# First attention of a 12-stage block: halo maxima of two head pairs shared, two normalisations moved late, and the maxima split by GpSimd

## The chip, the cores and the metric

The kernel runs on all 8 cores of one Trainium2 chip, with no traffic between the cores. The metric is the device time in microseconds of the slowest core. TensorE is called PE here, VectorE DVE, ScalarE ACT, GpSimd POOL and SyncE SP.

## The reference

The reference chains four residual blocks on an input x of 2 x 1024 tokens with 128 features: a softmax attention over all 1024 keys (16 heads of 8), a mixture of 8 experts (top 2), a bucketed attention with its MLP, and the same mixture again. What the change touches is the first one:

```python
q, k, v = (qkv[0] * scale, qkv[1], qkv[2])
attn = jnp.einsum('bhnd,bhmd->bhnm', q, k)
attn = jax.nn.softmax(attn, axis=-1)
out = jnp.einsum('bhnm,bhmd->bhnd', attn, v)
...
x = x + _L0_attn_a_ref(_layernorm(x, axis=-1), ...)
x = x + _L0_ffn_ref(_layernorm(x, axis=-1), ...)      # experts' weights w1, w2: 8 x 512 x 128 each
```

## The kernel before, in words

Each core has 256 own queries and 64 halo queries (needed by the bucketed attention later) against 1024 keys. The 16 heads are 8 pairs; the heads of a pair lie in the two halves of the PE's rows (`head_rows(j)`). Scores must be exact to float32 level, so q and k are held as bfloat16 parts stacked in `QA` and `KA`. Two further rows of each stack carry the negated row maximum of the scores, so that the matmul that makes the scores takes the maximum off by itself and ACT only has to do the exponential.

For that the maxima of a pair p have to be known before its scores. They cost five items ("max", p, c): c = 0 to 3 are the own queries (two tiles, two key halves, both heads), c = 4 the 64 halo queries of both heads. For each, PE writes 128 x 1024 scores into two of the four banks in `MB` (two slots in turn, `slot_free` waits for the slot), and DVE reduces them to two columns (`L973`). In c = 4 the two heads share a bank, and the code makes the second pair of matmuls wait for the first (`halo_first`, L1228). After c = 4 DVE's `split_max` joins the two key halves (minimum of the negated maxima, L944 and L945) and splits the result into two bfloat16 parts `mparts` (L947). ("turn", p) on PE turns the parts into rows (L1241, L1242), and ACT and DVE copy one head's rows each into `QA` (L799, L983). PE's scores of pair p wait for both copies.

The main loop goes over 8 pairs and 5 units each. In a unit PE makes the scores of two banks (L1284), ACT turns them into exponentials (L825), and behind the scores PE does the unit's extras from the table `SCHEDULE`: maxima of the next pairs, the turn of the next pair, four ("pv", k) of the pair group before (values, L1264), and ("norm", q): the transposed output of four heads, which DVE divides by the sums (`head_norm`, L955 and L960). The norm items run through the same two slots as the maxima. Row "odd" of the table has one norm in pairs 3 and 5, row "last" one in pair 7. `MAIN` is the flat list, and PE, DVE and ACT each walk it in order.

POOL meanwhile waits for the constants `later`, adds a bias to X, and splits the weights of experts 0 to 5 into high and low parts (`split_weights`): 4 pieces per expert, each a cast and a subtraction (L702, L704). Weights come through two buffers `WR`; SP issues the load of expert e once the pieces of expert e - 2 are done:

```python
if e >= 2:
    sp.wait_ge(S("w_low"), 4 * (e - 1))
sp.dma_start(WR[e % 2][:, :, :], dram["ffn_w"][e])
```

Experts 6 and 7 are split by DVE. Those of 6 stand in DVE's list straight behind the norm of pair 7 (L354, L356; it waits for the load of expert 6), and ahead of the last normalisation of the attention (L991, L995), on which the transposes back (L1307), the projection and the first mixture wait. `keep_warm` (L333) is dummy matmuls between PE's real ones.

## Time and profile before

| what | us |
|---|---|
| median of 2 runs | 200.39 (200.26 to 200.53) |
| the profiled execution | 200.31 |
| its span (slowest core) | 198.4 |
| DVE busy / PE busy / ACT busy / POOL busy | 141.0 / 182.7 / 127.0 / 51.9 |
| L973, the maxima's reductions, 40 of them | 47.6 |
| main loop, from the turn copy of pair 1 to the last normalisation | 36.1 to 93.9 |

The span is from the first to the last instruction of core 2; 1.9 us of the execution's time lie outside it. Busy shares are sums over stages with different limits, so the page says little about this change; what counts is the order in time within the attention, where the copy L983 of each turn marks the border between pairs.

### The profile page before, as it was taken

To read this page: it belongs to the slowest core of one execution; us is meant where nothing else is said; L and a number is where in the kernel's file an instruction comes from. 1 tells how busy PE (TensorE), PEld (TensorE's weight loads), DVE (VectorE), ACT (ScalarE), POOL (GpSimd) and SP (SyncE) were. 2 spreads that over 40 slices of the span, in tenths; PEclk is the share of its full clock that TensorE was granted. 3 is DMA by queue.
4 is the path that set the end of the run, shared out by engine and by line. 5 is a ranking of instruction groups with operands and counts; after the bars stand their busy time and mean duration, and the time that the engine had idled before them with its cause. 6 is when DMAs were issued, how large, how long until landed. Compare 5 with 4: busy or idle time off the path is not lost.

```text
span 198.4 us, 4149 instructions; the slowest of 8 cores (195.0 to 198.4 us)
## 1 busy us (share of the span) xinstructions
PE 182.7 (92%) x1583; PEld 113.4 (57%) x1583; DVE 141.0 (71%) x296; ACT 127.0 (64%) x262; POOL 51.9 (26%) x90
## 2 busy tenths in 40 slices
PE   7498988988989889999999999999999899999994
PEld 2343352423222232234589899975777565989993
DVE  3725997969898998650477889964988413776992
ACT  2116776968877786894559668832487372778751
POOL 0400000000699999200102004503150041200440
PEclk9759999999999999999999999999999999999999
DMA  6800112215714443300000640000000000006000
GB/s 123 217 23 0 50 57 69 71 63 167 288 29 111 156 129 111 110 3 0 0 5 1 163 103 3 2 0 0 3 0 5 0 3 0 0 10 207 0 0 26
DMA packets 5134, 11.44 MB, mean 58 GB/s; under 512 B 412, under 2 KB 3316, under 8 KB 4760
## 3 DMA queue, kind: packets, MB, share of 16 engines
q1 hardware_dynamic: 5116, 11.20, 19.3%
q8 instruction: 12, 0.20, 0.4%
q14 instruction: 6, 0.05, 0.1%
HBM read 10.53 MB, written 0.67 MB: 56 GB/s over the span
## 4 chain that ended last, share of the span: by engine, by line
PE 72%; DVE 13%; ACT 5%; issue 4%; DMA 3%; POOL 1%; SPq 0%; DVEq 0%; ACTq 0%
PE ps L401 13%; PE ps L383 12%; DVE mx L973 8%; PE ps L1264 7%; PE ps L333 4%; PE ps L1284 4%; DMA first<-in_first 3%; PE ps L1228 3%; PE ps L1351 3%; PE ps L1360 2%; PE ps L1162 2%; PE ps L1219 2%; PE ps L1094 2%; PE ps L1374 1%; PE ps L461 1%
## 5 line engine op out<-in xcount | busy, mean ns | idle before, releaser
L973 DVE TENSOR_REDUCE mx<-ps 128x2 f32<-128x1024 f32 x40 | 47.6, 1220 | 3.9 <-PE ps L1219 2.0
L825 ACT ACTIVATE EX<-ps 128x512 f32<-128x512 f32 x80 | 44.1, 595 | 8.8 <-PE ps L1284 7.7
L477 ACT ACTIVATE G<-ps,later 128x320 f32<-128x320 f32 (+1 forms) x64 | 27.5, 497 | 11.7 <-PE ps L383 11.1
L523 DVE TENSOR_TENSOR GL<-G,GH 128x640 fp32r<-128x640 f32 (+1 forms) x32 | 26.3, 833 | 2.6 <-ACT GH L486 1.1
L1264 PE MATMUL ps<-EX,Vs 128*9 128x320 f32 x256 | 22.5, 434 | 0.7 <-ACT KA L786 0.7
L333 PE MATMUL ps<-warmth 128*128 128x512 bf16 x72 | 21.1, 407 | 1.2 <-DVE warmth L912 1.2
L383 PE MATMUL ps<-XH,WH 128*128 128x320 f32 (+1 forms) x64 | 19.3, 301 | 0.0
L383 PE MATMUL ps<-XH,WL 128*128 128x320 f32 (+1 forms) x64 | 18.9, 296 | 0.0
L383 PE MATMUL ps<-XL,WH 128*128 128x320 f32 (+1 forms) x64 | 18.9, 296 | 0.0
L628 POOL TENSOR_TENSOR acc<-acc,yw 128x320 f32<-128x320 f32 (+1 forms) x12 | 9.9, 823 | 32.7 <-DVE yw L531 31.9
L401 PE MATMUL ps<-GH,WH 128*128 128x320 f32 (+1 forms) x64 | 18.2, 299 | 0.0
L704 POOL TENSOR_TENSOR WL<-WR,WH 128x256 fp32r<-128x256 f32 x24 | 17.4, 726 | 1.9
L401 PE MATMUL ps<-GH,WL 128*128 128x320 f32 (+1 forms) x64 | 17.9, 294 | 0.0
L328 POOL TENSOR_TENSOR rstd<-rstd,mhalf 128x3 f32<-128x3 f32 (+2 forms) x7 | 6.2, 889 | 42.6 <-DVE rstd L323 42.6
L1284 PE MATMUL ps<-QA,KA 50*128 50x64 bf16 (+1 forms) x256 | 15.7, 232 | 0.5 <-issue 0.2
L1284 PEld LDWEIGHTS ps<-QA,KA 50*128 50x128 bf16 x256 | 6.9, 94 | 13.7 <-ACT EX L825 10.8
L1219 PE MATMUL ps<-KA,QA 50*128 50x512 bf16 x64 | 12.3, 384 | 2.1 <-DVE mx L973 1.2
L401 PE MATMUL ps<-GL,WH 128*128 128x320 f32 (+1 forms) x64 | 14.0, 299 | 0.0
L486 ACT ACTIVATE GH<-G 128x640 fp32r<-128x640 f32 (+1 forms) x18 | 12.3, 686 | 0.6
L333 PEld LDWEIGHTS ps<-warmth 128*128 128x128 bf16 x72 | 6.8, 104 | 10.2 <-issue 4.3
L401 PEld LDWEIGHTS ps<-GH,WH 128*128 128x128 f32 x64 | 12.1, 189 | 1.0 <-issue 0.5
L383 PEld LDWEIGHTS ps<-XH,WH 128*128 128x128 f32 x64 | 12.1, 189 | 0.1
(202 smaller groups left out, 317.3 us busy)
## 6 DMA issues: line engine op xcount, KB each, us to landing
WR<-in_ffn_w SPq DMA_DIRECT2D x8, 512.0 KB, 3.6
CB<-m_combs SPq DMA_DIRECT2D x1, 1280.0 KB, 8.3
later<-in_later SPq DMA_DIRECT2D x1, 1117.0 KB, 5.0
CB<-m_combs SPq DMA_DIRECT2D x1, 1024.0 KB, 6.1
selects<-in_selects SPq DMA_DIRECT2D x1, 576.0 KB, 8.3
X<-in_x SPq DMA_DIRECT2D x2, 256.0 KB, 3.3
kst<-partk SPq DMA_DIRECT2D x3, 128.0 KB
KA<-kst SPq DMA_DIRECT2D x2, 192.0 KB
```

The source lines that it names most:

```text
L333: nc.tensor.matmul(ps[:, bank, :], warmth[:, 0:P], warmth[:, :], start=True, stop=True)
L383: ins = nc.tensor.matmul(ps[:, UB[f], 0:n], a[:, e, 0, w], x[:, 0:n], start=(k == 0), stop=(k == 2))
L401: return nc.tensor.matmul(y, a[:, e, 1, f * P:(f + 1) * P], g[e % 2][:, f, 0:n], start=(f == 0 and k == 0), stop=(f == FC - 1 and k == 2))
L477: nc.scalar.activation(G[e % 2][:, f, 0:n], ps[:, UB[f], 0:n], ACT.Gelu, bias=b1e[:, e, f:f + 1]).then_inc(S("gelu_out"), 1)
L486: nc.scalar.activation(GH[e % 2][:, f:f + 2, 0:n], G[e % 2][:, f:f + 2, 0:n], ACT.Copy)\
L523: nc.vector.tensor_tensor(GL[e % 2][:, f, 0:n], G[e % 2][:, f, 0:n], GH[e % 2][:, f, 0:n], ALU.subtract)\
L704: nc.gpsimd.tensor_tensor(wl, raw, wh, ALU.subtract).then_inc(S("w_low"), 1)
L825: nc.scalar.activation(to, s, ACT.Exp).then_inc(S("exp_done"), 1)
L973: nc.vector.tensor_reduce(to, ps[:, bank:bank + 2, :], AX, ALU.max, negate=True).then_inc(S("max_done"), 1)
L1219: nc.tensor.matmul(ps[:, bank + j, :], QA[head_rows(j), p, at:at + P], KA[head_rows(j), p, half], start=True, stop=True).then_inc(S(f"max_ ...
L1264: last = nc.tensor.matmul(ps[32 * h:32 * h + D + 1, OB, 0:TQ], Vs[:, k, 4 * q + h, :], EX[(2 * q + h // 2) % 3][:, k, h % 2, :], start=(k ...
L1284: ins = nc.tensor.matmul(ps[:, SB[(2 * f + j) % 3], i * n:i * n + n], KA[head_rows(j), p, s * P:(s + 1) * P], QA[head_rows(j), p, at:at + ...
```

## The change

Pairs 0 and 1 keep their own halo item. From pair 2 on an even pair p has two halo items, c = 4 and 5, one per key half; each holds the halo queries of pairs p and p + 1 (partitions 0 to 63 and 64 to 127) and both heads (one bank each), with no wait between its matmuls; the odd pair has none. So an even pair has six items, an odd one four, and the number stays 40. The schedule moves the items accordingly; norms 0 and 1 move from pairs 3 and 5 to pair 6 (row "late"). DVE only joins the key halves (`join_max`, one instruction); the split into two bfloat16 parts is done by POOL (`split_max`, two instructions with a wait between), in this order: the splits of pairs 0 to 3 ahead of the wait for `later`, pair 4's behind the bias, then 4 pieces of weights, pair 5's, 4 pieces, pair 6's, 4 pieces, pair 7's, and then the 12 pieces that are left.

```diff
--- before.py
+++ after.py
@@ -48,7 +48,7 @@
 HEAD_ROWS = 64
 BEFORE_MAX = 4
 MAX_PARTS = 2
-SPLITS = 3
+SPLITS = 2
 USED_ROWS = NR * D + MAX_PARTS
 
 
@@ -90,33 +90,41 @@
 SCHEDULE = dict(
     first=([("v", 0), ("max", 1, 2)], [("qstack", 2)], [("max", 1, 3), ("kstack", 2, 0), ("max", 1, 4), ("kstack", 2, 1)],
            [("max", 2, 0), ("kstack", 3, 0)], [("turn", 1), ("max", 2, 1), ("v", 1), ("max", 2, 2)]),
-    second=([("qstack", 3), ("max", 1, 3)], [("max", 1, 4), ("kstack", 3, 1)], [("pv", 0), ("max", 2, 0), ("pv", 1)],
-            [("pv", 2), ("max", 2, 1)], [("turn", 1), ("pv", 3), ("max", 2, 2)]),
-    odd=([("max", 1, 3)], [("max", 1, 4)], [("max", 2, 0), ("pv", 0)], [("norm",), ("pv", 1)],
-         [("pv", 2), ("turn", 1), ("max", 2, 1), ("pv", 3), ("max", 2, 2)]),
-    even=([("pv", 4), ("max", 1, 3)], [("max", 1, 4)], [("max", 2, 0), ("pv", 5)], [("pv", 6)],
+    second=([("qstack", 3), ("max", 1, 3)], [("kstack", 3, 1), ("max", 1, 4)], [("pv", 0), ("max", 1, 5), ("pv", 1)],
+            [("pv", 2), ("max", 2, 0)], [("turn", 1), ("pv", 3), ("max", 2, 1)]),
+    odd=([("max", 1, 3)], [("max", 1, 4)], [("max", 1, 5), ("pv", 0)], [("max", 2, 0), ("pv", 1)],
+         [("pv", 2), ("turn", 1), ("pv", 3), ("max", 2, 1)]),
+    even=([("pv", 4), ("max", 1, 2)], [("max", 1, 3)], [("max", 2, 0), ("pv", 5)], [("pv", 6)],
           [("turn", 1), ("max", 2, 1), ("pv", 7), ("max", 2, 2)]),
-    last=([("norm",), ("warm", 1)], [("warm", 3)], [("warm", 1), ("pv", 0)], [("pv", 1)],
+    late=([("pv", 4), ("max", 1, 2)], [("max", 1, 3)], [("pv", 5), ("norm", 0)], [("pv", 6)],
+          [("turn", 1), ("norm", 1), ("pv", 7), ("warm", 1)]),
+    last=([("norm", 2), ("warm", 1)], [("warm", 3)], [("warm", 1), ("pv", 0)], [("pv", 1)],
           [("pv", 2), ("pv", 3), ("pv", 4), ("pv", 5)]))
 TURNED_AT, VALUES_OUT_AT = (4, 0), (4, 1)
 
 
+def last_max(p):
+
+    return 4 if p < 2 else 3 if p % 2 else 5
+
+
+def columns_of_max(p):
+
+    return 5 if p < 2 else 4 if p % 2 else 6
+
+
 def extras(p, u):
 
-    row = "first" if p == 0 else "second" if p == 1 else "last" if p == PAIRS - 1 else "odd" if p % 2 else "even"
+    row = {0: "first", 1: "second", PAIRS - 2: "late", PAIRS - 1: "last"}.get(p, "odd" if p % 2 else "even")
     todo = []
     for kind, *of in SCHEDULE[row][u]:
         if kind in ("max", "turn") and p + of[0] >= PAIRS:
             continue
         if kind in ("max", "turn"):
             of = [p + of[0]] + of[1:]
-        if kind == "norm":
-            of = [(p - 3) // 2]
         if kind == "pv":
             of = [p // 2 if p % 2 else p // 2 - 1, of[0]]
         todo.append((kind, *of))
-    if (p, u) == (PAIRS - 2, UNITS - 1):
-        todo.append(("warm", 3))
     return todo
 
 
@@ -213,9 +221,9 @@
                 selects, c5 = packed("selects", SELECTS, BF16, early)
                 SEL = {k: v.rearrange("p (s m) -> p s m", s=3) for k, v in c5.items()}
             EX.append(sb("EX2", [P, STEPS, 2, TQ], F32, one))
-            mx = sb("mx", [P, 2, 2, 5], F32, one)
-            mf = sb("mf", [P, 2, 5], F32, one)
-            mparts = sb("mparts", [P, 2, 5, MAX_PARTS], BF16, one)
+            mx = sb("mx", [P, 2, 2, 6], F32, one)
+            mf = sb("mf", [P, 2, 6], F32, one)
+            mparts = sb("mparts", [P, 2, 6, MAX_PARTS], BF16, one)
         with ExitStack() as two:
             XH = sb("XH", [P, TQ], F32R, two)
             XL = sb("XL", [P, TQ], F32R, two)
@@ -691,27 +699,48 @@
             g.wait_ge(S("consts_set"), 2)
             norm_power(g, 0, 4, 1, rstd)
             norm_power(g, 4, 8, 2, rstd)
-            nc.gpsimd.memset(Vs[:, :, :, D:D + 1], 1.0).then_inc(S("vs_set"), 1)
-
-            def split_weights(e):
-
-                g.wait_ge(S(f"w_in{e % 2}"), 16 * (e // 2 + 1))
-                for i in range(4):
-                    c = (slice(None), i // 2, slice(256 * (i % 2), 256 * (i % 2) + 256))
-                    wh, wl, raw = WH[:, e][c], WL[:, e][c], WR[e % 2][c]
-                    nc.gpsimd.tensor_copy(wh, raw).then_inc(S("w_high"), 1)
-                    g.wait_ge(S("w_high"), 4 * e + i + 1)
-                    nc.gpsimd.tensor_tensor(wl, raw, wh, ALU.subtract).then_inc(S("w_low"), 1)
-
+            nc.gpsimd.memset(Vs[:, :, :, D:D + 1], 1.0).then_inc(S("consts_set"), 1)
+
+            def split_max(p):
+
+                n = columns_of_max(p)
+                m, parts, done = mf[:, p % 2, 0:n], mparts[:, p % 2, 0:n], S("max_split")
+                g.wait_ge(S("max_joined"), p + 1)
+                if p >= 2:
+                    g.wait_ge(S("turned"), p - p % 2)
+                nc.gpsimd.tensor_copy(parts[:, :, 0], m).then_inc(done, 1)
+                g.wait_ge(done, SPLITS * p + 1)
+                nc.gpsimd.tensor_tensor(parts[:, :, 1], m, parts[:, :, 0], ALU.subtract).then_inc(done, 1)
+
+            def split_weights(e, i):
+
+                if i == 0:
+                    g.wait_ge(S(f"w_in{e % 2}"), 16 * (e // 2 + 1))
+                c = (slice(None), i // 2, slice(256 * (i % 2), 256 * (i % 2) + 256))
+                wh, wl, raw = WH[:, e][c], WL[:, e][c], WR[e % 2][c]
+                nc.gpsimd.tensor_copy(wh, raw).then_inc(S("w_high"), 1)
+                g.wait_ge(S("w_high"), 4 * e + i + 1)
+                nc.gpsimd.tensor_tensor(wl, raw, wh, ALU.subtract).then_inc(S("w_low"), 1)
+
+            def split_some(lo, hi):
+
+                for k in range(lo, hi):
+                    split_weights(k // 4, k % 4)
+
+            for p in range(ON_CHIP):
+                split_max(p)
             g.wait_ge(S("later_in"), 16)
-            g.wait_ge(S("vs_set"), 1)
+            g.wait_ge(S("consts_set"), 3)
 
             nc.gpsimd.tensor_tensor(hbk[:, :], colb[:, BKC:BKC + 1], hm[:, 0:1], ALU.mult).then_inc(S("hbk_set"), 1)
             nc.gpsimd.tensor_scalar(hbv[:, :], bvb, hm[:, 1:2], None, ALU.mult).then_inc(S("hbv_set"), 1)
             for t, n in ((0, P), (1, P), (2, BK)):
                 nc.gpsimd.tensor_tensor(X[0:n, t, :], X[0:n, t, :], bpa[0:n, :], ALU.add).then_inc(S("x_biased"), 1)
-            for e in range(E - LATE_EXPERTS):
-                split_weights(e)
+            for p in range(ON_CHIP, PAIRS):
+                split_max(p)
+                if p < PAIRS - 1:
+                    split_some(4 * (p - ON_CHIP), 4 * (p - ON_CHIP) + 4)
+            split_some(4 * (PAIRS - 1 - ON_CHIP), 4 * (E - LATE_EXPERTS))
             norm_power(g, 0, 3, RSTD_AT["n0"] + 1, rstd)
             nc.gpsimd.memset(L[:, :, :], 0.0).then_inc(S("l_clear"), 1)
             mix0.gpsimd(g)
@@ -787,7 +816,7 @@
                                      bias=onecol[:, 0:1]).then_inc(S("ka_out"), 1)
 
             def v_out(i):
-                act.wait_ge(S("vs_set"), 1)
+                act.wait_ge(S("consts_set"), 3)
                 act.wait_ge(S("a_v"), i + 1)
                 nc.scalar.activation(Vs[:, 4 * i:4 * i + 4, :, 0:D].rearrange("p m h d -> p (m h) d"),
                                      ps[:, OB, :].rearrange("p (m d) -> p m d", d=D), ACT.Copy).then_inc(S("v_out"), 1)
@@ -934,17 +963,13 @@
             ve.wait_ge(S("k_ready"), 1)
             nc.vector.tensor_copy(partk[:, 0, 0:512], ps[:, 0, :]).then_inc(S("k_copied0"), 1)
 
-            def split_max(p):
-
-                m, parts, done = mf[:, p % 2, :], mparts[:, p % 2], S("max_split")
-                halves_of = mx[:, p % 2, 0, :], mx[:, p % 2, 1, :]
-                ve.wait_ge(S("max_done"), max_number(p, 4))
+            def join_max(p):
+
+                n = columns_of_max(p)
+                ve.wait_ge(S("max_done"), max_number(p, last_max(p)))
                 if p >= 2:
-                    ve.wait_ge(S("turned"), p - 1)
-                nc.vector.tensor_tensor(m, *halves_of, ALU.min).then_inc(done, 1)
-                nc.vector.tensor_tensor(parts[:, :, 0], *halves_of, ALU.min).then_inc(done, 1)
-                ve.wait_ge(done, SPLITS * p + 2)
-                nc.vector.tensor_tensor(parts[:, :, 1], m, parts[:, :, 0], ALU.subtract).then_inc(done, 1)
+                    ve.wait_ge(S("max_split"), SPLITS * (p - 1))
+                nc.vector.tensor_tensor(mf[:, p % 2, 0:n], mx[:, p % 2, 0, 0:n], mx[:, p % 2, 1, 0:n], ALU.min).then_inc(S("max_joined"), 1)
 
             def head_norm(q, bank):
 
@@ -969,10 +994,10 @@
                     seen += 1
                     for j in range(2):
                         ve.wait_ge(S(f"max_full{j}"), seen)
-                    to = mx[:, p % 2, c % 2, c - c % 2:c - c % 2 + 2] if c < 4 else mx[:, p % 2, :, 4]
+                    to = mx[:, p % 2, :, 4] if p < 2 and c == 4 else mx[:, p % 2, c % 2, c - c % 2:c - c % 2 + 2]
                     nc.vector.tensor_reduce(to, ps[:, bank:bank + 2, :], AX, ALU.max, negate=True).then_inc(S("max_done"), 1)
-                    if c == 4:
-                        split_max(p)
+                    if c == last_max(p):
+                        join_max(p)
                 if item[0] == "qstack":
                     p = item[1]
                     ve.wait_ge(S("q_stacked"), p)
@@ -1211,8 +1236,19 @@
                     if p == ON_CHIP:
                         pe.wait_ge(S("rows_in"), 4 * 16)
                         pe.wait_ge(S("stacks_in"), STACKS_IN)
+                if (p, c) in ((2, 4), (2, 5)):
+                    pe.wait_ge(S("ka_out"), c + 1)
+                    pe.wait_ge(S("qa_out"), 3)
                 slot_free(("max", p, c))
-                if c < 4:
+                if c >= 4 and p >= 2:
+                    half = slice(512 * (c - 4), 512 * (c - 4) + 512)
+                    for i in range(2):
+                        for j in range(2):
+                            last = nc.tensor.matmul(ps[BK * i:BK * i + BK, bank + j, :], QA[head_rows(j), p + i, 0:BK],
+                                                    KA[head_rows(j), p + i, half], start=True, stop=True)
+                            if i:
+                                last.then_inc(S(f"max_full{j}"), 1)
+                elif c < 4:
                     at = OWN_AT + P * (c // 2)
                     half = slice(512 * (c % 2), 512 * (c % 2) + 512)
                     for j in range(2):
@@ -1239,8 +1275,8 @@
                     for t in range(2):
                         at = OWN_AT + P * t
                         nc.tensor.matmul(ps[max_rows(j), bank, at:at + P], mparts[:, p % 2, 2 * t + j, :], identb, start=True, stop=True)
-                    last = nc.tensor.matmul(ps[max_rows(j), bank, 0:BK], mparts[:, p % 2, 4, :],
-                                            identb[:, HEAD_ROWS * j:HEAD_ROWS * j + BK], start=True, stop=True)
+                    halo, at = (mparts[:, p % 2, 4, :], BK * j) if p < 2 else (mparts[:, 0, 4 + j, :], BK * (p % 2))
+                    last = nc.tensor.matmul(ps[max_rows(j), bank, 0:BK], halo, identb[:, at:at + BK], start=True, stop=True)
                 last.then_inc(S("turned"), 1)
 
             def do_norm(q):
```

POOL, before: the bias and the start of the weights' pieces, with no maxima among them (`X` is the residual input, `WR` a raw weight buffer, `WH` and `WL` its two parts).

```order
L712 TENSOR_TENSOR X<-X,later 128x128 x2
L712 TENSOR_TENSOR X<-X,later 64x128
L702 CAST WH<-WR 128x256
L704 TENSOR_TENSOR WL<-WR,WH 128x256
L702 CAST WH<-WR 128x256
L704 TENSOR_TENSOR WL<-WR,WH 128x256
```

In the change the same engine, from pair 6's split to pair 7's (`mf` the joined maxima, `mparts` their parts):

```order
L711 CAST mparts<-mf 128x6
L713 TENSOR_TENSOR mparts<-mf,mparts 128x6
L721 CAST WH<-WR 128x256
L723 TENSOR_TENSOR WL<-WR,WH 128x256
L721 CAST WH<-WR 128x256
L723 TENSOR_TENSOR WL<-WR,WH 128x256
L721 CAST WH<-WR 128x256
L723 TENSOR_TENSOR WL<-WR,WH 128x256
L721 CAST WH<-WR 128x256
L723 TENSOR_TENSOR WL<-WR,WH 128x256
L711 CAST mparts<-mf 128x4
L713 TENSOR_TENSOR mparts<-mf,mparts 128x4
```

Pieces 9 to 12 now stand between two splits, and pieces 13 to 24 behind pair 7's.

DVE in the middle of the loop, before, from the turn copy of pair 3 to that of pair 4:

```order
L983 CAST QA<-ps 2x320
L973 TENSOR_REDUCE mx<-ps 128x2 x4
L944 TENSOR_TENSOR mf<-mx 128x5
L945 TENSOR_TENSOR mparts<-mx 128x5
L947 TENSOR_TENSOR mparts<-mf,mparts 128x5
L973 TENSOR_REDUCE mx<-ps 128x2
L955 RECIPROCAL rs<-ps 128x2x4
L955 RECIPROCAL rs<-ps 64x4
L960 TENSOR_TENSOR HN<-ps,rs 128x2x32
L960 TENSOR_TENSOR HN<-ps,rs 64x32
L983 CAST QA<-ps 2x320
```

In the change, from the turn copy of pair 3 to that of pair 5:

```order
L1008 CAST QA<-ps 2x320
L998 TENSOR_REDUCE mx<-ps 128x2 x5
L972 TENSOR_TENSOR mf<-mx 128x6
L998 TENSOR_REDUCE mx<-ps 128x2
L1008 CAST QA<-ps 2x320
L998 TENSOR_REDUCE mx<-ps 128x2 x3
L972 TENSOR_TENSOR mf<-mx 128x4
L998 TENSOR_REDUCE mx<-ps 128x2
L1008 CAST QA<-ps 2x320
```

Between two turns there were five reductions, three small instructions and in odd pairs a norm; now there are six reductions and one small instruction in an odd pair, four and one in an even pair.

DVE at the end of the loop, before, behind the last reduction:

```order
L944 TENSOR_TENSOR mf<-mx 128x5
L945 TENSOR_TENSOR mparts<-mx 128x5
L947 TENSOR_TENSOR mparts<-mf,mparts 128x5
L983 CAST QA<-ps 2x320
L955 RECIPROCAL rs<-ps 128x2x4
L955 RECIPROCAL rs<-ps 64x4
L960 TENSOR_TENSOR HN<-ps,rs 128x2x32
L960 TENSOR_TENSOR HN<-ps,rs 64x32
L354 CAST WH<-WR 128x512
L356 TENSOR_TENSOR WL<-WR,WH 128x512
```

In the change, from the turn copy of pair 7 on:

```order
L1008 CAST QA<-ps 2x320
L980 RECIPROCAL rs<-ps 128x2x4
L980 RECIPROCAL rs<-ps 64x4
L985 TENSOR_TENSOR HN<-ps,rs 128x2x32
L985 TENSOR_TENSOR HN<-ps,rs 64x32
L980 RECIPROCAL rs<-ps 128x2x4
L980 RECIPROCAL rs<-ps 64x4
L985 TENSOR_TENSOR HN<-ps,rs 128x2x32
L985 TENSOR_TENSOR HN<-ps,rs 64x32
L362 CAST WH<-WR 128x512
L364 TENSOR_TENSOR WL<-WR,WH 128x512
```

Two norms stand there instead of one, and expert 6's halves are where they were, behind the norm of pair 7.

## Rows read from the trace of the kernel before

**Rows 1.** The page: the chain that ended last, by engine.

```profile
PE 72%; DVE 13%; ACT 5%; issue 4%; DMA 3%; POOL 1%; SPq 0%; DVEq 0%; ACTq 0%
```

**Rows 2.** DVE in order of time: start, length, [idle before it, who ended it].

```profile
46.40 0.50 DVE L983 CAST QA<-ps 2x320 bf16<-2x320 f32 x1
52.96 0.50 DVE L983 CAST QA<-ps 2x320 bf16<-2x320 f32 x1 [0.46 <-PE ps L1242]
53.48 4.73 DVE L973 TENSOR_REDUCE mx<-ps 128x2 f32<-128x1024 f32 x4
58.25 0.33 DVE L944 TENSOR_TENSOR mf<-mx 128x5 f32<-128x5 f32 x1
58.86 1.21 DVE L973 TENSOR_REDUCE mx<-ps 128x2 f32<-128x1024 f32 x1
61.14 0.50 DVE L983 CAST QA<-ps 2x320 bf16<-2x320 f32 x1 [0.61 <-PE ps L1242]
68.28 0.50 DVE L983 CAST QA<-ps 2x320 bf16<-2x320 f32 x1 [0.16 <-PE ps L1242]
76.56 0.50 DVE L983 CAST QA<-ps 2x320 bf16<-2x320 f32 x1 [0.28 <-PE ps L1242]
83.58 0.50 DVE L983 CAST QA<-ps 2x320 bf16<-2x320 f32 x1 [0.86 <-PE ps L1242]
```

**Rows 3.** All runs of DVE's third split instruction (ns, least/median/most).

```profile
L947 DVE TENSOR_TENSOR mparts<-mf,mparts x8: 169/208/709, 25.5 to 82.1; 128x5 bf16<-128x5 f32 x8
```

**Rows 4.** PE around one halo item of pair 5, in order of time.

```profile
64.08 0.40 PE L1228 MATMUL ps<-KA,QA 50*64 50x512 bf16 x2 [0.26 <-DVE mx L973]
64.66 0.40 PE L1228 MATMUL ps<-KA,QA 50*64 50x512 bf16 x2 [0.18 <-PE ps L1228]
65.00 0.39 PE L1284 MATMUL ps<-QA,KA 50*128 50x256 bf16 x4
```

**Rows 5.** Groups by line: busy us, mean ns, idle before.

```profile
L825 ACT ACTIVATE EX<-ps 128x512 f32<-128x512 f32 x80 | 44.1, 595 | 8.9 <-PE ps L1284 7.9
L799 ACT ACTIVATE QA<-ps 2x320 bf16<-2x320 f32 x8 | 3.4, 427 | 1.7 <-PE ps L1242 1.6
```

**Rows 6.** POOL in order of time; 24 pieces from 56.22 on.

```profile
54.25 0.19 POOL L709 TENSOR_TENSOR hbk<-later 128x1 f32<-128x1 f32 x1 [45.43 <-DMA later<-in_later]
56.22 0.39 POOL L702 CAST WH<-WR 128x256 fp32r<-128x256 f32 x1
82.64 0.40 POOL L702 CAST WH<-WR 128x256 fp32r<-128x256 f32 x1
```

**Rows 7.** The page's DMA issues: KB each, median us to landing.

```profile
WR<-in_ffn_w SPq DMA_DIRECT2D x8, 512.0 KB, 3.6
```

**Rows 8.** DVE's expert 6 and what follows it, in order of time.

```profile
86.18 0.41 DVE L354 CAST WH<-WR 128x512 fp32r<-128x512 f32 x1
87.69 0.69 DVE L356 TENSOR_TENSOR WL<-WR,WH 128x512 fp32r<-128x512 f32 x1
93.90 0.43 DVE L991 RECIPROCAL rs<-ps 128x4 f32<-128x4 f32 x3 [5.52 <-PE ps L1302]
```

**Rows 9.** The chain that ended last, in order of time, pieces between 94 and 101.

```profile
94.47 0.33 PE ps L1307
97.53 0.61 PE ps L433 x3
98.14 0.75 PE ps L333 x3
98.89 0.81 PE ps L439 x6
100.27 0.82 PE ps L444 x6
```

**Rows 10.** PE at the start in order of time; granted clock in tenths, 40 slices.

```profile
7.87 0.44 PE L1081 MATMUL ps<-first,XN 128*128 128x128 f32 x2 [2.04 <-DMA first<-in_first]
PEclk9759999999999999999999999999999999999999
```

## The prediction

> **What bounds the attention now.** I read the page's chain first: PE holds 72% of it, DVE 13% [rows 1]. That says that both engines take turns, so I went to DVE's order of time, with the turn copy L983 as the border between pairs [rows 2]. The copies stand at 46.40, 52.96, 61.14, 68.28, 76.56 and 83.58 us, so the pairs that lead to the turns of 3 to 7 take 6.56, 8.18, 7.14, 8.28 and 7.02. The long ones are odd and hold a norm. In the odd one shown DVE is the limit: the copy (0.52 to the next start), four reductions in 4.73, a split that keeps the reduction behind it waiting from 58.25 to 58.86, a reduction of 1.21, 0.61 idle for the turn, and a norm, to which the rest up to 61.14 is left: 0.46. In the even ones DVE's idle is small too, but PE has a full queue: one halo item waits 0.26 for DVE and then holds PE from 64.08 to 65.00, with a pause of 0.18 between its halves [rows 4]. ACT is next: 44.1 / 80 = 0.55 per exponential, so ten of them, a turn copy of 0.43 and in even pairs another copy like it come to 6.4 a pair [rows 5].
>
> POOL is far from any limit until the loop's end: it waits for the constants until 54.25, then does 24 pieces, the first at 56.22, the last at 82.64, that is 26.42 / 23 = 1.15 each [rows 6]. A load of weights takes 3.6 [rows 7]. DVE's part of expert 6 runs from 86.18 to 88.38, then DVE idles 5.52 until the last values are there, at 93.90 [rows 8]. Those 5.52 us are the cover on which this change draws.
>
> **The change, part by part.**
>
> *Splits off DVE.* Three small instructions, 0.61 from the first's start to the next reduction's [rows 2], become one; the third alone took 0.17 to 0.71 [rows 3]. The join is L944 again, 0.33 in that row; with its gap I take 0.25.
>
> *Odd pairs, to the turns of 4 and 6.* DVE now does six reductions: 0.52 + 5 x 1.18 + 0.25 + 1.19 = 7.9. POOL's two small instructions have to be done under the last reduction. Their price is bounded from below by POOL's instruction on one column, 0.19, from above by its cast of 256 columns, 0.39 [rows 6]: 0.4 to 0.8 for two, and 0.46 taken, since six columns lie near one; with some 0.1 for each of two hand-overs, and the turn's matmuls, DVE waits 0 to 0.3. So 7.9 to 8.2 against 8.18 and 8.28. I take 7.9: 0.3 and 0.4 gained. The same two instructions in the even pairs have slack in front of the turn.
>
> *Even pairs, to the turns of 3, 5 and 7.* The halo item is gone from them, and DVE has four reductions (5.5 with all else). On PE 0.92 + 0.26 fall away: 7.14 - 1.18 = 5.96. That is below ACT's 6.4, so ACT is late next: 6.56, 7.14 and 7.02 become 6.4 each, gains of 0.15, 0.75 and 0.6. The ends of this term: nothing, if PE's order holds ACT up as before, and 1.18 each where ACT overlaps better.
>
> *The halo items themselves* keep their number of matmuls, four per 128 x 1024 scores; without the pause each takes under 0.92. In odd pairs, where DVE is the limit, that is worth nothing.
>
> *Pairs 0 and 1*: the same items in nearly the same order, the limit there being stacks and PE; 0, between +0.3 (POOL's split of pair 0 under no cover) and -0.3.
>
> *Norms 0 and 1* move to pair 6. Their DVE work, 0.46 each as above, falls where DVE has only three reductions and a join left; their transposes take PE some 0.6 each, as the three small matmuls of L433 [rows 9], one of the two ahead of the turn. Both are within the 6.4.
>
> So the turn copy of pair 6 comes 0.15 + 0.3 + 0.75 + 0.4 = 1.6 earlier, at 75.0, and the last values 2.2 earlier: the normalisation L991 could start at 91.7.
>
> *POOL's pieces.* This is where the gain goes. Pair 4's split stands behind the constants and the bias (56.2) and its maxima come at about 59, so that costs nothing. But POOL then waits for pair 5's, 6's and 7's maxima in turn, with four pieces (4.6) in each gap of 6.4 to 8. For pair 7: behind the turn of pair 6 PE does values, the pair's item 1, scores, values, item 2, scores, item 3. If all three were ready at once, three reductions would end at 75.0 + 0.52 + 3.55 = 79.1; for PE's other items between them I add 0.6, an estimate, as DVE will wait for the first. That is 79.65; join 79.9, POOL's split 80.5. Only twelve pieces are done by then; before, that piece number was reached at 70. SP issues the load of expert 6 when piece 20 is done: 80.5 + 8 x 1.15 = 89.7, where it was 56.22 + 20 x 1.15 = 79.2. It lands at 89.7 + 3.6 = 93.3. DVE, in order, waits for it behind the norm of pair 7, splits for 2.2 [rows 8] and is free at 95.5. Queued behind it is L991, and for L991 wait the transposes back L1307 [rows 9], the projection, POOL's power and the whole mixture. So **L991 starts at 95.5 instead of 93.9: +1.6**, a stall of 3.8 that eats the 2.2 and more. POOL itself ends its pieces at 94.3, before L991, so its next work is not late. DVE is slower beside a busy POOL, by the split instruction that took 0.17 to 0.71 [rows 3]; 0 to 0.5 for expert 6's first half, taken as 0. The Trainium skill's page "GPSIMD Engine Reference", section "1. Specifications", says that the two engines share SBUF interfaces and contend when a DVE instruction has two SBUF inputs. By it the join, which has two, would be as slow as the instruction removed (0.7 at worst) and each pair's gain smaller by 0.4.
>
> *The clock.* PE has nothing between the last residual, which would end at about 92.3, and L1307 at 95.5 + 0.56 = 96.1: 3.8 idle, and no `keep_warm` in it. The only such pause in the trace is 2.04, at the start; within it and the thin work behind it the granted clock fell from 2.4 to 1.2 GHz, and was at a half for a whole slice of 5 us [rows 10]. If it falls here, the PE pieces on the chain behind, 0.33 + 0.61 + 0.75 + 0.81 + 0.82 = 3.3 [rows 9], up to double. I take half of that, **+1.5**, as the fall may come late or be made up; the ends are 0 and 3.3, plus some 1 to 2 if it reaches into the mixture, which PE bounds. The Trainium skill's page "TensorE: Matmul & The Clock Gate", section "Why this matters for your kernels", has the rule that idle gaps between bursts of matmuls put the clock back to half; a gap like this one breaks it, the trace's start agrees with it, and no gap inside the loop does.
>
> **Sum.** Against the profiled execution, 200.31 (the median of the runs is 200.39, 0.08 above): -2.2 + 3.8 + 1.5 = +3.1, so 203.4.
>
> **The rivals.**
>
> 1. *The wait is there, the clock holds*: +1.6, 202.0. For it: core 2's clock is full through every short gap behind 20 us. Against it: the one pause shown is half as long and cost the clock. Chance 0.25.
>
> 2. *The attention gains more than the stall, faster than before.* L991 would come at the turn copy of pair 6 + 20.5, against 93.9 now, so the copy would have to be before 73.4, which is 3.2 earlier than 76.56. Between 46.40 and 76.56 DVE loses five splits at 0.61 - 0.25, two norms at 0.46, 2.7 in all, and has 0.46 + 0.61 + 0.16 + 0.28 = 1.5 of idle ahead of the turn copies [rows 2]; if all of both went, the copy would come 4.2 earlier, L991 at 92.9, and the time would be 199.3. Against it: an odd pair with six reductions takes 7.9 with no idle at all. Chance 0.10.
>
> 3. *The clock stays at a half into the mixture*, where PE is full: +1.6 + 3.3 + 1.5 = +6.4, and with less of each, 204.5 to 206.7. It decides from the point where the low stretch outlasts 101 us. Chance 0.15.
>
> 4. *The covers are as meant*: expert 6 arrives in time, since POOL is at its maxima earlier than I count, and only the gain of 2.2 stands: 198.2. It needs pair 7's split 3.8 earlier, at 76.7, just behind the turn of pair 6. Chance 0.05.
>
> The forecast has 0.45.
>
> **The numbers.** The predicted time is the forecast's, 203.4. The cases give 198.2, 199.3, 202.0, 203.4 and some 205.5. The range of 8 in 10 leaves out rivals 2 and 4 in part and the end of rival 3: 199.9 to 205.3. A measurement of this kernel can tell 2% from no change, that is 196.4 and 204.4. Faster by over 2%: only an end of rival 4 below what I can find, 0.02. Slower by over 2%: most of rival 3 and the upper end of the forecast, 0.18. Within: 0.80.
>
> **What would show it.** Odd pairs of about 7.9 and even pairs of about 6.4 between turn copies. POOL's four pieces with a pause behind them in pairs 4 to 6, and 12 in a row to about 94. DVE's cast of expert 6 behind an idle of some 5, released by the load, and L991 at once behind it rather than behind PE. PE idle for over 3 us before the transposes back, with the granted clock below one there. It is wrong if expert 6's cast starts before 90, if L991 still waits for PE, or if the turn copy of pair 6 lies before 73.4.

## The result and the profile after

The changed kernel takes **203.5 us** (median; 202.13 to 206.39) against 200.69 for the kernel before, measured beside it. The ratio is 1.0126, with a 95% interval of 1.009 to 1.0161: slower by 1.3%, certain in its sign and inside the 2% band of no change. The forecast was 203.4. Of some kernels below, most runs fell in a state in which the granted clock was held down in the mixtures on most cores (107 to 114 us from there to the end instead of 97.4), so of those only the intervals of the attention in front of them are used, which ran at the full clock.

The profiled execution took 203.34, its slowest core being 7. Its page begins so, with the chain that ended last by engine and the granted clock in 40 slices, which answer to [rows 1, 10]:

```profile
span 201.5 us, 4147 instructions; the slowest of 8 cores (199.0 to 201.5 us)
PEclk9859999999999999998599999999999999999999
PE 63%; DVE 16%; POOL 6%; ACT 4%; DMA 4%; issue 4%; SPq 0%; DVEq 0%; ACTq 0%
```

POOL's share of the chain went from 1% to 6%, PE's from 72% to 63%, and the clock has a new dip in the middle: a slice with 8 and one with 5 tenths, around 95 us. Here are DVE's turn copies (start, length, operation, and in brackets the idle time before with its releaser), with the first odd pair between them in full, for comparison with [rows 2]:

```profile
45.92 0.50 DVE L1008 CAST QA<-ps 2x320 bf16<-2x320 f32 x1
...
52.48 0.50 DVE L1008 CAST QA<-ps 2x320 bf16<-2x320 f32 x1 [0.74 <-PE ps L1279]
53.01 5.75 DVE L998 TENSOR_REDUCE mx<-ps 128x2 f32<-128x1024 f32 x5
58.80 0.17 DVE L972 TENSOR_TENSOR mf<-mx 128x6 f32<-128x6 f32 x1
58.88 1.22 DVE L998 TENSOR_REDUCE mx<-ps 128x2 f32<-128x1024 f32 x1
60.41 0.50 DVE L1008 CAST QA<-ps 2x320 bf16<-2x320 f32 x1 [0.31 <-PE ps L1279]
...
66.92 0.50 DVE L1008 CAST QA<-ps 2x320 bf16<-2x320 f32 x1 [0.65 <-PE ps L1279]
...
74.85 0.50 DVE L1008 CAST QA<-ps 2x320 bf16<-2x320 f32 x1 [0.32 <-PE ps L1279]
...
81.32 0.50 DVE L1008 CAST QA<-ps 2x320 bf16<-2x320 f32 x1 [1.29 <-PE ps L1279]
```

The odd pair is six reductions and one join, as the change says: nothing of the splits is left on DVE. The 0.31 of idle ahead of the copy is the wait for PE's turn, and not for POOL: POOL's split lies under the last reduction (59.03 to 59.50), and PE, busy without a pause from 57.2 on, comes to the turn at 60.05. From the first turn copy to the seventh it is now 45.11 us, and 47.47 before: **the attention loop gained 2.36** between the slowest cores, 2.6 at the median of the cores, as those of the kernel before scatter from 47.37 to 47.93. What took it back stands behind it. POOL around its last split, and some of its pieces (same columns):

```profile
79.62 0.19 POOL L711 CAST mparts<-mf 128x4 bf16<-128x4 f32 x1 [1.10 <-DVE mf L972]
79.89 0.21 POOL L713 TENSOR_TENSOR mparts<-mf,mparts 128x4 bf16<-128x4 f32 x1
80.03 0.40 POOL L721 CAST WH<-WR 128x256 fp32r<-128x256 f32 x1
...
88.55 0.73 POOL L723 TENSOR_TENSOR WL<-WR,WH 128x256 fp32r<-128x256 f32 x1
```

Piece 20 ends at 89.28, and only then is expert 6's load issued. DVE at the other end of that load, and PE behind DVE:

```profile
92.86 0.48 DVE L362 CAST WH<-WR 128x512 fp32r<-128x512 f32 x1 [8.70 <-DMA WR<-in_ffn_w]
93.38 1.09 DVE L364 TENSOR_TENSOR WL<-WR,WH 128x512 fp32r<-128x512 f32 x1
...
95.45 0.30 DVE L1016 RECIPROCAL rs<-ps 128x4 f32<-128x4 f32 x3
```
```profile
91.94 0.43 PE L306 MATMUL ps<-X,first 64*64 64x128 f32 x2
95.91 0.99 PE L1343 MATMUL ps<-first,HN 128*128 128x128 f32 x3 [3.53 <-DVE HN L1020]
97.23 1.68 PE L1348 MATMUL ps<-later,XT 128*128 128x128 f32 x6
```

The last normalisation (L1016, which was L991 in [rows 8]) has no idle of its own before it: it stands directly behind expert 6, which stands behind 8.70 of waiting for a DMA. PE has been idle for 3.53 when its transposes start. What that does to the clock is in the windows of this core (stretch, length, then busy time and number of instructions of PE, PEld, DVE, ACT and POOL, the granted clock, the DMA share and GB/s):

```profile
93.00:94.00 1.00, 0.00 (x0) 0.00 (x0) 0.96 (x2) 0.00 (x0) 0.84 (x2) 0.96 0.00 0
94.00:95.00 1.00, 0.00 (x0) 0.00 (x0) 0.96 (x3) 0.00 (x0) 0.00 (x0) 0.50 0.11 8
...
99.00:100.00 1.00, 1.00 (x3) 0.30 (x2) 0.62 (x5) 0.28 (x2) 0.27 (x1) 0.50 0.00 0
100.00:101.00 1.00, 1.00 (x5) 0.52 (x3) 0.28 (x2) 0.00 (x0) 0.68 (x2) 0.63 0.00 0
101.00:102.00 1.00, 1.00 (x7) 0.62 (x7) 0.56 (x3) 0.44 (x1) 0.00 (x0) 1.00 0.00 0
```

The clock falls to a half (1.2 GHz) at 94, while PE does nothing, and stays there until about 100.5, while PE is full. The stretch from the last normalisation to the mixture's first matmul took 7.12 before and 8.57 here, 1.45 more. All eight cores fell to a half; the extra time is 0.77 to 2.27, 1.2 at the median. They did not fall at the same point: core 5 did so between 96 and 97 us, when its transposes were already running again.

So the balance of core 7 against the slowest core before: -2.36 in the loop, +3.81 from the seventh turn copy to the last normalisation (10.32, now 14.13), +1.45 from there to the mixture, and 97.4 for the rest in both: +2.9. The profiled executions differ by 3.0, the medians by 2.8.

### The profile page after: what moved, and what is told of

The parts are those of the page before. It is cut to its first block, busy times and chain, and to the rows that moved or that the text cites. A ratio compares the mean times of both kernels' runs of the same rounds, so it can differ in the third digit from the quotient of the medians.

```text
span 201.5 us, 4147 instructions; the slowest of 8 cores (199.0 to 201.5 us)
## 1 busy us (share of the span) xinstructions
PE 182.8 (91%) x1581; PEld 113.4 (56%) x1581; DVE 138.4 (69%) x280; ACT 127.5 (63%) x262; POOL 55.0 (27%) x106
## 4 chain that ended last, share of the span: by engine, by line
PE 63%; DVE 16%; POOL 6%; ACT 4%; DMA 4%; issue 4%; SPq 0%; DVEq 0%; ACTq 0%
PE ps L409 12%; PE ps L391 12%; DVE mx L998 9%; PE ps L1300 5%; PE ps L341 4%; POOL WL L723 3%; PE ps L1387 3%; PE ps L1255 2%; DMA X<-in_x 2%; PE ps L1396 2%; PE ps L1320 2%; DMA WR<-in_ffn_w 2%; PE ps L1119 2%; POOL WH L721 1%; PE ps L1410 1%
## 5 line engine op out<-in xcount | busy, mean ns | idle before, releaser
L341 PE MATMUL ps<-warmth 128*128 128x512 bf16 x70 | 22.2, 432 | 1.2 <-DVE warmth L941 1.2
L711 POOL CAST mparts<-mf 128x6 bf16<-128x6 f32 (+2 forms) x8 | 1.5, 193 | 48.3 <-DVE mf L972 48.3
```

Source lines behind the costliest of these rows:

```text
L341: nc.tensor.matmul(ps[:, bank, :], warmth[:, 0:P], warmth[:, :], start=True, stop=True)
```

## The experiments

The theory was the prediction's own: the loop gains some 2.2; POOL's twelve pieces behind pair 7's split make expert 6's load late; DVE waits for it with the last normalisation queued behind; and PE's idle costs clock. Its rivals were that the wait costs and the clock doesn't, and that the loop's gain is less than counted and the stretch behind it late for another reason, such as POOL's split in front of the turn.

The intervals of the attention are read from every profile and stand in the table at the end of this part. On cores without a dip of the clock, their medians agree between the two profiles of a kernel to 0.02 up to the seventh copy; only the kernel with the splits on DVE scatters by some tenths, and so do the cores of the kernel before.

### Spread: POOL's pieces before the maxima

```
-            for p in range(ON_CHIP, PAIRS):
+            for p, lo, hi in ((4, 0, 5), (5, 5, 12), (6, 12, 17), (7, 17, 24)):
                 split_max(p)
-                if p < PAIRS - 1:
-                    split_some(4 * (p - ON_CHIP), 4 * (p - ON_CHIP) + 4)
-            split_some(4 * (PAIRS - 1 - ON_CHIP), 4 * (E - LATE_EXPERTS))
+                split_some(lo, hi)
```

Nothing changes but which pieces stand between which splits: 5, 7, 5, 7 for 4, 4, 4, 12. It ran twice.

> The changed kernel with POOL's pieces of weights spread 5, 7, 5 and 7 behind the splits of pairs 4 to 7, instead of 4, 4, 4 and 12. My theory (DVE waits in order for expert 6's load, which hangs on piece 20): piece 20 is done near 83.5, the load lands near 87, DVE is through with expert 6 before 90 and the last normalisation starts at 91.6, as soon as PE has the last values; PE's pause of 3.5 and the half clock behind it are gone; 198.3, that is 5.2 below the changed kernel and 2.4 below the one before. Rival A (the loss is contention of a busy POOL with DVE in the loop's end): POOL is busy for the same 28 us in all, and to 88, so at most half of the loss goes: 201 to 202. Rival B (splitting the maxima on POOL is what costs, since a piece of 1.15 can stand in front of a split): seven pieces in a gap of 8.2 make that worse, turn copies come later, 203.5 or above.

> The kernel with POOL's pieces spread 5, 7, 5 and 7, once more, in a run in which PE's clock is not held down on most cores. Theory (expert 6's load): last normalisation at 91.6, no pause on PE, 198.3; on the four cores of the earlier profile whose clock was 0.98 to 1.0 the spans were 192.5 to 195.7, so perhaps less, 197. Rival A (contention): 201 to 202. Rival B (POOL's splits cost): 203.5 or above.

Measured: ratio to the kernel before **0.9884** (0.9818 to 0.9949), its runs 197.96, 198.26 and 199.42; the first turn copy to the last normalisation 55.70 in both sets of profiles, against 59.13 in the changed kernel and 57.98 before. DVE of core 1, in order of time:

```profile
86.24 0.43 DVE L362 CAST WH<-WR 128x512 fp32r<-128x512 f32 x1 [3.14 <-DMA WR<-in_ffn_w]
...
90.73 0.43 DVE L1014 RECIPROCAL rs<-ps 128x4 f32<-128x4 f32 x3 [1.66 <-PE ps L1336]
```

DVE still waits for the load, but is through expert 6 by 89.1, and the normalisation again waits for PE. With it PE's idle went, and the stretch to the mixture is 7.03. One edit of POOL's order turns +1.3% into -1.2%: the late load is the cause of the loss, and the changed kernel's other parts are a gain. The rivals of the expectation fall: contention alone would have left 201 to 202, and the splits on POOL 203.5 or above.

### Expert 6 behind the last normalisation

```
-                if item == ("norm", QUADS - 2):
-                    for half in range(2):
-                        split_weights(ve, E - LATE_EXPERTS, half)
```

The two halves go behind the last normalisation: one ahead of the layer norm's vector work, one inside it. POOL's order is the changed kernel's, so the load is just as late, but nothing is queued behind it.

> The changed kernel with DVE's two halves of expert 6 moved from ahead of the attention's last normalisation to two places behind it, where DVE waits for others: one before the statistics of the next norm, one before its scaling. POOL's order stays (piece 20 at 89.3, load at 92.9). My theory: the last normalisation starts at 91.6; the first half waits for the load until 92.9 and ends at 94.0, where the statistics could have begun at some 93.7; about 0.5 is lost there, the clock stays full: 198.9 (198.3 to 199.8). Rival A (contention with POOL): POOL is as busy as in the changed kernel, so 203 or little less. Rival C (DVE's work of 2.2 us for expert 6, and not its place, is on the path behind the loop): 201 or above.

> The kernel with DVE's halves of expert 6 in its two waits behind the last normalisation, once more. Theory: 198.9 (198.3 to 199.8). Rival A: 203 or little less. Rival C (the 2.2 us of DVE's work and not its place): 201 or above.

Measured: ratio **0.9891** (0.9854 to 0.9928), runs 198.61 to 198.82. DVE of core 7:

```profile
91.33 0.43 DVE L1015 RECIPROCAL rs<-ps 128x4 f32<-128x4 f32 x3 [7.63 <-PE ps L1338]
...
92.73 0.97 DVE L364 CAST WH<-WR 128x512 fp32r<-128x512 f32 x1 [0.70 <-DMA WR<-in_ffn_w]
...
95.34 0.42 DVE L364 CAST WH<-WR 128x512 fp32r<-128x512 f32 x1
```

The load lands as late as it did (counted from the first turn copy, 56.73 on core 1, which has no dip, and 56.65 on core 7 of the changed kernel). The normalisation runs at 91.33, when PE has the values. On the way to the mixture the halves cost 0.56 at the median of the cores (7.59 for 7.03): nothing on three cores, where the load was there or 0.18 late, and 0.94 on two, where it was 0.70 and 0.83 late. This separates the load's lateness from its place in DVE's queue: it is the instruction queued behind the wait that lost the 3.65. POOL was as busy as in the changed kernel and DVE did the same work for expert 6, so the rivals of contention (203) and of that work itself (201 or above) fall too.

### Matmuls that keep the clock, in PE's idle

```
                 put_residual("n0", X, *WITH_HALO[-1])
+                keep_warm(15, 3)
```

The wait stays; only the clock is meant to change.

> The changed kernel with 15 dummy matmuls (some 3.2 us) on PE in its pause, ahead of the transposes back. The wait of DVE stays. My theory: the last normalisation still starts at 95.4, the granted clock stays at full, and the way from it to the mixture's first matmul is 7.1 again instead of 8.6: 202.0, 1.5 below the changed kernel. If the clock costs nothing: 203.5. If it costs more than the page of core 7 shows (the cores differ in when it falls): 201.

> The changed kernel with 15 dummy matmuls in PE's pause, once more. Theory: DVE's wait stays, the last normalisation at 95.4, the clock holds, 202.0. If the clock costs nothing: 203.5.

Measured: 201.69 in the only run whose time can be compared, so there is no ratio; but the intervals are plain. PE of core 7, and a window of it (stretch, length, PE busy and its instructions, granted clock, DMA share, GB/s):

```profile
91.55 3.41 PE L341 MATMUL ps<-warmth 128*128 128x512 bf16 x15
95.56 0.64 PE L1344 MATMUL ps<-first,HN 128*128 128x128 f32 x3 [0.60 <-DVE HN L1020]
...
96.36 1.03 PE L1349 MATMUL ps<-later,XT 128*128 128x128 f32 x6
```
```profile
94.00:96.00 2.00, 1.40 (x8) 1.00 0.88 246
```

The granted clock is full where it was a half. The transposes take 0.64 where they took 0.99, the six matmuls behind them 1.03 where they took 1.68. At the median of the cores the seventh copy to the normalisation is still 14.15, and the stretch to the mixture 6.93 instead of 8.31 (8.57 on core 7). So holding the clock gave back 1.4 to 1.6; 0.1 of it goes below spread's 7.03, for a reason that no run shows. The stall of 3.65 stands here without the clock's fall. No run has the fall without the stall.

### Both remedies

The edits of spread and of expert 6, together.

> Both edits: the pieces spread 5, 7, 5 and 7, and DVE's halves of expert 6 behind the last normalisation. With the spread alone DVE's work of 2.2 ends before 90 and lies under PE's values, so its place should not matter: the same as the spread alone, 198.3, or 0.1 to 0.3 more where a half outlasts the wait it lies in. Where it is faster than the spread alone, expert 6 was still on the path there.

Measured: ratio 0.9897 (0.9804 to 0.999), intervals those of spread to 0.01. With the load early, its place in DVE's queue costs nothing; the second remedy adds none.

### The splits back on DVE

```
-                nc.vector.tensor_tensor(mf[:, p % 2, 0:n], mx[:, p % 2, 0, 0:n], mx[:, p % 2, 1, 0:n], ALU.min).then_inc(S("max_joined"), 1)
...
+                nc.vector.tensor_tensor(m, a, b, ALU.min).then_inc(S("max_joined"), 1)
+                nc.vector.tensor_tensor(parts[:, :, 0], a, b, ALU.min).then_inc(S("max_split"), 1)
...
+                nc.vector.tensor_tensor(parts[:, :, 1], m, parts[:, :, 0], ALU.subtract).then_inc(S("max_split"), 1)
```

The waits between the lines, and POOL's side of the edit, are left out here. POOL only splits weights, without a pause; the shared halo and the late norms stay.

> The changed kernel with the splits of the maxima back on DVE (three small instructions behind the last item of a pair, as before) and POOL's 24 pieces in a row from 56 on; shared halo and late norms stay. My theory: no wait for expert 6, no pause, full clock. Even pairs stay at 6.5, odd pairs take 7.93 plus 0.3 to 0.6 for the split beside a busy POOL, 8.3 to 8.4 each; the last values at 92.4: 199.1 (198.7 to 199.9). If sharing the halo and late norms bring nothing without POOL's help: 200.7 as before. Rival B (POOL's splits are what costs): also 199, so this run tells little against B alone, but with the spread pieces it does.

> The changed kernel with the maxima's splits back on DVE and POOL's pieces in a row, once more. In the earlier profile the clock was held down in the mixtures, not in the attention, and there the way from the turn copy of pair 1 to the mixture's first matmul was 63.4, against 62.7 with POOL's splits and spread pieces, and 64.9 before. So 198.9: POOL's splits are worth 0.7, the shared halo and the late norms 1.5.

Measured, in intervals only: pair 3 takes 8.1 to 8.66 and pair 5 8.40 against 7.93 and 8.08 of spread, pair 4 is 6.53 to 6.89 against 6.50, and the seventh copy to the normalisation is 10.48, with no stall. The whole attention is 56.25 to 57.1 on cores without a dip. So POOL's splits are worth 0.55 to 1.4 in all, if POOL's other work is dealt so that nobody waits for it; and without them, with POOL's 24 pieces in a row, the stall is gone. No run gives a time of the whole kernel to set against the expected 198.9 to 199.1.

### The norms back in their pairs

Spread, with the norms 0 and 1 in pairs 3 and 5, in front of `("pv", 1)` of row `odd`.

> The kernel with pieces spread 5, 7, 5 and 7, and norms 0 and 1 back in pairs 3 and 5. Each odd pair is DVE's and gets 0.46 to 0.55 of norm: 8.4 instead of 7.93; pair 6 gives back up to 0.1. Theory: 199.3, the late norms are worth 1.0. If PE bounds odd pairs: their transposes cost 0.5 each there too, the same size. If the pair 6 is what the late norms lengthen (PE): 198.5.

Measured: 57.34, 1.64 more than spread; odd pairs 9.14 instead of 7.93, pair 6 6.09 instead of 6.44. I had expected 8.4. PE and DVE of core 0:

```profile
55.42 0.55 PE L1288 MATMUL ps<-first,OT 128*128 128x128 f32 x3 [0.66 <-DVE mx L998]
```
```profile
58.23 0.50 DVE L1008 CAST QA<-ps 2x320 bf16<-2x320 f32 x1 [1.06 <-PE ps L1279]
```

A norm in an odd pair costs DVE its 0.46, and PE's three transposes besides, which wait 0.66 for DVE to free their place and then keep the turn waiting: DVE idles 1.06 ahead of the copy, 0.31 in the changed kernel. Beside six reductions, an item that needs both engines in turn costs more than its work on either.

### Each pair its own halo item

Spread, with the halo items and the rows of the schedule as before the change; POOL's splits and the late norms stay.

> The kernel with pieces spread 5, 7, 5 and 7, POOL's splits and late norms, but each pair with its own halo item, as before the change (five items a pair, with the wait between its matmuls). DVE then has 0.52 + 5 x 1.18 + 0.25 + a turn's wait of 0.2 = 6.9 in each pair, PE some 7.0. Against the shared halo with 7.93 and 6.5 in turn that is 14.0 for two pairs, not 14.4. Theory: sharing the halo brings nothing by itself here, since the number of reductions stays and they are dealt six and four: 198.0, the same as the spread alone within 0.6. If the wait between the halo's matmuls is on the path in every pair, as the 0.92 of PE in the rows of before suggest: 200.

Measured: 57.46, 1.76 more than spread, where I had thought that the sharing might bring nothing. Pair 1 is 10.28 (9.71 in spread, 10.29 before), even pairs 7.14 and 7.40 (6.50, 6.44), odd pairs 7.80 (7.93, 8.08). So sharing takes 0.57 from pair 1 and 0.64 and 0.96 from pairs 4 and 6, and gives back 0.13 and 0.28 in the odd ones. How much of that is the pause between the halo's matmuls, and how much the order of the items, no run separates.

### Dealing the reductions evenly

```
-    even=([("pv", 4), ("max", 1, 2)], [("max", 1, 3)], [("max", 2, 0), ("pv", 5)], [("pv", 6)],
-          [("turn", 1), ("max", 2, 1), ("pv", 7), ("max", 2, 2)]),
+    even=([("pv", 4), ("max", 1, 2)], [("max", 1, 3)], [("max", 2, 0), ("pv", 5)], [("pv", 6), ("max", 2, 1)],
+          [("turn", 1), ("pv", 7), ("max", 2, 2)]),
```

Spread, with one reduction moved from behind an even pair's turn to ahead of it: five and five, in place of four and six.

> The kernel with pieces spread 5, 7, 5 and 7, and one reduction moved from odd pairs to even ones: item 1 of the pair after next is now ahead of the turn, in the fourth unit of pairs 2 and 4, where DVE idles for 0.65 to 0.74. So five reductions stand between any two turns instead of four and six. Theory (odd pairs are DVE's, even pairs ACT's): odd pairs 7.93 - 1.18 = 6.8, even pairs 6.5 + 0.4 = 6.9, two pairs 13.7 instead of 14.4; the last normalisation about 1.3 earlier than with the spread alone, 197.0 (196.5 to 197.8). PE's waits of 0.3 in odd pairs go too, so its granted clock should stay full in the loop on every core. Rival (PE bounds the odd pairs once DVE is lighter): 7.3 for them, 197.8. Rival (the turn's slot waits for the extra reduction, so that the turn is late in even pairs): no gain, 198.3.

Measured: 55.07, 0.63 less than spread, half of what I expected: pairs 2 and 4 are 7.24 and 7.18 (6.9 expected), pairs 3 and 5 7.00 (6.8 expected). On core 5 DVE now waits 0.49 for PE's turn at the end of pair 3, so it is no longer DVE alone that sets the odd pairs. It is the shortest attention of all. The only run whose time can be compared took 199.17, though, above spread's median of 198.26. Four cores of that run had spans of 193.3 to 193.7 at a mean clock of 0.99, the other four 196.6 to 197.3 at 0.97. In the profile of another execution two cores had this lower mean, and both show a dip in pair 3 (8.5 for 7.00; last section). The expectation that the clock would stay full on every core, with PE's waits for DVE gone from the odd pairs, missed. So the kernel is short where the clock holds, but no run had it hold on all cores, and whether it beats spread is open.

### The intervals side by side

Microseconds, medians over those cores of one profile that have no dip within the interval; "pair n" is from its own turn copy to the next.

| kernel | pair 1 | 2 | 3 | 4 | 5 | 6 | 7th copy to last norm | 1st copy to last norm | on to the mixture |
|---|---|---|---|---|---|---|---|---|---|
| before | 10.29 | 6.56 | 8.18 | 7.26 | 8.34 | 7.02 | 10.31 | 57.98 | 7.11 |
| changed | 9.71 | 6.56 | 7.93 | 6.51 | 7.93 | 6.47 | 14.08 | 59.13 | 8.31 |
| spread | 9.71 | 6.56 | 7.93 | 6.50 | 8.08 | 6.44 | 10.48 | 55.70 | 7.03 |
| expert 6 behind | 9.71 | 6.56 | 7.93 | 6.50 | 7.93 | 6.47 | 10.48 | 55.58 | 7.59 |
| clock kept | 9.71 | 6.56 | 7.93 | 6.50 | 7.93 | 6.47 | 14.15 | 59.25 | 6.93 |
| norms back | 9.71 | 6.56 | 9.14 | 6.50 | 9.14 | 6.09 | 10.22 | 57.34 | 7.03 |
| own halo | 10.28 | 6.56 | 7.80 | 7.14 | 7.80 | 7.40 | 10.48 | 57.46 | 7.03 |
| evenly dealt | 9.71 | 7.24 | 7.00 | 7.18 | 7.00 | 6.47 | 10.48 | 55.07 | 7.04 |

## Why the prediction was right, and where it missed

**The sum**'s three terms held: -2.2 in the loop (measured -2.36, and +0.16 of PE's work behind it), +3.8 of stall (3.65, as 14.13 less spread's 10.48), +1.5 of clock (1.45 on the slowest core, 1.2 at the median). The experiments took out the stall with the clock's fall, and the clock's fall alone, and each gave back what its term said. The timing of POOL's pieces was right to half a microsecond: piece 20 at 89.28 (forecast 89.7), the load landed at 92.86 (93.3), the normalisation at 95.45 (95.5).

**Within the loop, terms were mis-sized, and by luck made up for each other.** Pairs 0 and 1 were put at no change, between +0.3 and -0.3, as "the same items in nearly the same order": pair 1 fell by 0.57. The own-halo kernel has 10.28 there, so that belongs to the shared halo, with its rows of the schedule; PE starts pair 1's values earlier there, as the K stack now stands ahead of its last item. That it is this order and not the halo item without its pause is argued, not shown. The other way, pair 2 was to gain 0.15 with ACT as its limit and gained nothing, and pairs 4 and 6 gained 0.63 and 0.55 for 0.75 and 0.6. They ended at 6.5, near ACT's 6.4.

**POOL's two small instructions** took 0.19 and 0.21, 0.40 in all from 79.62 to 80.03, for 0.46 taken. They were done under the last reduction, as foreseen. The odd pair came out at 7.93 for 7.9, but not by the working: DVE's own part was 7.62 (from 52.48 to 60.10 in the lines above), since the join kept the next reduction waiting for 0.08 and not 0.25 and the five reductions took 5.75 and not 5.9; the other 0.31 is the wait for PE's turn, which the sum of 7.9 left out.

**The norms' price** in the prediction was DVE's 0.46. It held for the new places, but understated the old ones: in an odd pair with six reductions they would have cost 1.2. The late norms, beside a shared halo, save 2.27 in pairs 3 and 5 (9.14 twice, for 7.93 and 8.08) and lose 0.61 in pair 6 and behind it (6.44 for 6.09, 10.48 for 10.22), which leaves the 1.64.

**DVE beside a busy POOL** was taken as 0 for expert 6's halves. Its first subtraction took 1.09; the second, when POOL had ended, 0.69; expert 6 took 2.59 for 2.2. The load landed 0.4 earlier than forecast, and that hid the miss. The Trainium skill's "GPSIMD Engine Reference", section "1. Specifications", says that VectorE instructions with two SBUF inputs contend with GpSimd for the SBUF interfaces, and the prediction asked what that would do to the join. In the changed kernel the join took 0.17 on every core, since POOL stands idle at each join, waiting for it. In spread POOL is in mid-piece, and there it is, here in pair 5 of core 1 (DVE in order of time), with the turn copy behind it:

```profile
72.06 0.60 DVE L970 TENSOR_TENSOR mf<-mx 128x6 f32<-128x6 f32 x1
72.58 1.21 DVE L996 TENSOR_REDUCE mx<-ps 128x2 f32<-128x1024 f32 x1
73.82 0.50 DVE L1006 CAST QA<-ps 2x320 bf16<-2x320 f32 x1
```

The copy has no idle before it any more (0.31 in the changed kernel), and pair 5 takes 8.08 for 7.93. The Trainium skill's rule agrees with this trace where POOL was busy. In spread it cost 0.15 in pair 5 and nothing in pairs 3, 4 and 6, where the prediction had put 0.4 on each pair: the join was 0.43 longer, and DVE's idle took up the rest.

**The clock's fall** was foretold from a pause of 2.04 at the start and came on all eight cores (behind an idle of 3.53 on core 7), at about the forecast's price. The Trainium skill's rule of idle gaps, in "TensorE: Matmul & The Clock Gate", section "Why this matters for your kernels", agrees: 15 matmuls in the gap held the clock and gave 1.4 back. The prediction's sentence beside it, that no gap inside the loop breaks the rule, was no safeguard: on one core of the changed kernel the clock fell inside the loop, with no gap above 0.37 (last section).

Of the **rivals**, "the wait is there, the clock holds" fell on the windows; "the covers are as meant" is what spread became, at 198.3 where the rival gave 198.2: between the two stands only the order of POOL's pieces. "The attention gains more than the stall" needed the turn copy of pair 6 to come 3.2 earlier; it came 1.7 earlier, at 74.85. "The clock stays at a half into the mixture" fell as well: on core 7 it was full again by 101, and the mixture's first matmul came at 104.0.

## What to carry over

When an engine's side job (here, splitting weights) is cut into slots between waits for another engine, count the slots and not the sum of the work: the loads that depend on its progress move with the last slot, and one in-order wait for such a load stops everything queued behind it. The two remedies are a fuller dealing of the slots, and moving the waiting instruction behind the one that matters; each gave back all of the loss here, and together no more than one. An item that needs two engines in turn cost least in the pair where neither was the limit, and a gap of several microseconds on PE has to be charged with the slower matmuls behind it as well.

## What the runs showed of the hardware

**The clock can dip inside a busy loop.** In the profile of the changed kernel core 3 took 9.4 for pair 5, where all others took 7.93. Its PE in order of time, and its windows (stretch, length, PE busy and its instructions, granted clock, DMA share, GB/s):

```profile
65.06 0.39 PE L1255 MATMUL ps<-KA,QA 50*128 50x512 bf16 x2 [0.33 <-DVE mx L998]
...
66.19 0.41 PE L1247 MATMUL ps<-KA,QA 50*64 50x512 bf16 x4 [0.32 <-DVE mx L998]
...
67.32 0.41 PE L1247 MATMUL ps<-KA,QA 50*64 50x512 bf16 x4 [0.37 <-DVE mx L998]
...
69.49 1.26 PE L1300 MATMUL ps<-EX,Vs 128*9 128x320 f32 x8
```
```profile
64.00:67.00 3.00, 2.28 (x36) 1.00 0.00 0
...
68.00:69.00 1.00, 1.00 (x14) 0.53 0.84 295
69.00:70.00 1.00, 1.00 (x10) 0.50 0.37 148
...
71.00:72.00 1.00, 1.00 (x13) 0.76 0.00 0
```

No gap is longer than 0.37, and yet the clock went to a half for some 3 us, behind three short waits for DVE's reductions; that core lost 1.5. But the same three waits (0.33, 0.32 and 0.37) stand in pair 5 of core 7, and in pair 3 of core 3 itself, where the clock stayed full. It is on none of the eight cores profiled of the kernel before, and on none to five cores of each profile of the others, the one with its own halo items among them, always in an odd pair. In the evenly dealt kernel PE had no wait for DVE just ahead of the dip of core 7, but waits of 0.44 and 0.35 for ACT's exponentials. So these waits do not suffice for a dip, and they need not be waits for DVE; that thin work in the odd pairs has a part in it is a reading of where the dips occur, not shown. Why one core has the dip and the next, with the same work, has not is open. It adds to the scatter of the runs, since a run counts its slowest core: of spread's three, the one profiled took 199.42, and its slowest core is the one with the dip.

**Sizes of the contention of DVE and POOL.** Instructions of DVE with two inputs in SBUF, beside a busy POOL: up to 0.75 for 0.17 (128 x 4 to 6, the longest in the evenly dealt kernel), up to 1.11 for 0.69 (128 x 512). Its casts there, with one input, took up to 0.97 for 0.42, which I had not expected. Its reductions, which read PSUM, stayed at 1.2.
